# Two sets of buffers for the gathered rows, split loads of the first head, and one cast moved to ScalarE

### What does this kernel compute?

```python
h = tok_embedding(x)
h = h + attn0(layernorm(h))            # softmax(q k^T * 16**-0.5) v; k and v from a latent of 64
h = h + moe(layernorm(h))              # 8 experts, the two best of each token, weighted
h = h + attn1(layernorm(h))            # softmax(q k^T / 16**-0.5 + alibi) v
h = h + fp4_mlp(layernorm(h))          # operands rounded to FP4 in blocks of 16
```

### What does the change do?

A second index tile and four more homes for gathered rows let chunk n+2 be fetched while chunk n+1 is in use; gathers 0 and 1 are issued at the start. The cast that makes the second bf16 part becomes a ScalarE copy, and VectorE's two subtractions stand apart in its order; in A the values are kept ahead of the keys' last subtraction. The first head's loads are split: queries by SyncE before chunk 4's stores, keys by ScalarE, the rest after the stores. The second head's loads come a chunk later. The first head's row maxima are placed before the last store of keys.

```diff
         if shares:
             slots, weight, slot_out = shares
-            which = sb("which", [128, CHUNK * 2], I32)
-            got = [(q_rows[2], k_rows[2])[s // 2][:].bitcast(F32)[:, s % 2 * 512:s % 2 * 512 + 512
-                                                                 ].rearrange("p (k d) -> p k d", k=2) for s in range(CHUNK)]
+            which = [sb(f"which{c}", [128, CHUNK * 2], I32) for c in range(2)]
+            homes = [(t[:].bitcast(F32), at) for t, at in ((q_rows[2], 0), (q_rows[2], 512), (k_rows[2], 0), (k_rows[2], 512),
+                                                           (low_half[2], 0), (low_half[2], 512), (low_half[2], 1024))]
+            homes.append((out_n[1][:], 0))
+            got = [t[:, at:at + 512].rearrange("p (k d) -> p k d", k=2) for t, at in homes]
             a, b, var, root, inv_root = (sb(n, [128, CHUNK], F32) for n in ("a", "b", "var", "root", "inv_root"))
...
-            gathered = sem("gathered", lasting=True)
+            gathered = [sem(f"gathered{c}", lasting=True) for c in range(2)]
             added_share = sem("added_share")
...
+        def keys_of(h, first, last):
+            return parts_k[first:last, bass.ds(h.n, 1), :, :].rearrange("c a d n -> c (a d) n")
+
+        def load_queries(eng, h):
+
+            D = HEAD_DIM
+            for rows, at in ((q_rows[h.slot], 0), (low_half[h.slot][:, 0:SEQ], 64)):
+                for first, copies, part in ((0, 2, 0), (2 * D, 1, 1)):
+                    eng.dma_start(rows[at + first:at + first + copies * D, :],
+                                  parts_q[part, bass.ds(h.n, 1), :, :].to_broadcast([copies, D, SEQ])).then_inc(loaded_max[h.slot], 16)
+                if bias_rows:
+                    eng.dma_start(rows[at + KX:at + KX_ALL, :], bias_rows[0][bass.ds(h.n, 1), :, :].rearrange("a d n -> (a d) n")
+                                  ).then_inc(loaded_max[h.slot], 16)
+
+        def load_keys(eng, h):
+
+            D = HEAD_DIM
+            k, k_low = k_rows[h.slot], low_half[h.slot][:, SEQ:].rearrange("p (a n) -> p a n", n=512)
+            odd_blocks = lambda x: x.rearrange("d (m t n) -> d m t n", t=2, n=512)[:, :, 1, :]
+            for at, first, last in ((0, 0, 2), (2 * D, 0, 1)):
+                eng.dma_start(k[at:at + (last - first) * D, :], keys_of(h, first, last)).then_inc(loaded_max[h.slot], 16)
+            for at, part in ((64, 0), (64 + D, 1), (64 + 2 * D, 0)):
+                eng.dma_start(k_low[at:at + D, :, :], odd_blocks(parts_k[part, h.n])).then_inc(loaded_max[h.slot], 16)
+            if bias_rows:
+                eng.dma_start(k[KX:KX_ALL, :], bias_rows[1][h.n]).then_inc(loaded_max[h.slot], 16)
+                eng.dma_start(k_low[64 + KX:64 + KX_ALL, :, :], odd_blocks(bias_rows[1][h.n])).then_inc(loaded_max[h.slot], 16)
+
...
             def load(h):
...
+                load_queries(sp, h)
+                load_keys(sp, h)
+                load_rest(h)
+
+            def load_rest(h):
+
+                q, k, D = q_rows[h.slot], k_rows[h.slot], HEAD_DIM
                 if h.n < 4:
                     sp.wait_ge(ones_ready, h.n + 1)
                 for at, part in ((KX_ALL, 1), (KX_ALL + D, 0), (KX_ALL + 2 * D, 2)):
-                    sp.dma_start(q[at:at + D, :], rows_of(parts_q, part, 1)).then_inc(loaded[h.slot], 16)
+                    sp.dma_start(q[at:at + D, :], parts_q[part, bass.ds(h.n, 1), :, :].to_broadcast([1, D, SEQ])
+                                 ).then_inc(loaded[h.slot], 16)
                 for at, first, last in ((KX_ALL, 1, 3), (KX_ALL + 2 * D, 0, 1)):
-                    sp.dma_start(k[at:at + (last - first) * D, :], keys_of(first, last)).then_inc(loaded[h.slot], 16)
+                    sp.dma_start(k[at:at + (last - first) * D, :], keys_of(h, first, last)).then_inc(loaded[h.slot], 16)
...
             for n in range(CHUNKS):
                 if n == CH:
-                    for x in range(2):
-                        sp.wait_ge(stored[x], 48 * CH)
-                    load(Head(0, 0))
-                for x in range(2):
-                    store(x, n)
+                    sp.wait_ge(stored[0], 48 * CH)
+                    load_queries(sp, Head(0, 0))
+                store(0, n)
+                if n == CHUNKS - 1:
+                    place_max(Head(0, 0))
+                store(1, n)
                 if n == CH:
-                    load(Head(0, 1))
+                    load_rest(Head(0, 0))
+                if n == CH + 1:
+                    load_queries(sp, Head(0, 1))
+                    load_keys(sp, Head(0, 1))
+            load_rest(Head(0, 1))
             for x in range(2):
                 sp.wait_ge(stored[x], 48 * CHUNKS)
             sp.wait_ge(rows_normed, CHUNKS)
             load(Head(0, 2))
-            place_max(Head(0, 0))
...
             def gather(n):
 
-                pool.wait_ge(added_share, n * CHUNK * 2)
-                nc.gpsimd.tensor_copy(which[:], slots[:, n * CHUNK:(n + 1) * CHUNK, :].rearrange("p a k -> p (a k)"))
+                if n >= 2:
+                    pool.wait_ge(added_share, (n - 1) * CHUNK * 2)
+                nc.gpsimd.tensor_copy(which[n % 2][:], slots[:, n * CHUNK:(n + 1) * CHUNK, :].rearrange("p a k -> p (a k)"))
                 pool.drain()
                 for s in range(CHUNK):
                     for k in range(2):
-                        nc.gpsimd.indirect_dma_start(got[s][:, k, :], None, slot_out, bass.IndirectOffsetOnAxis(
-                            ap=which[:, s * 2 + k:s * 2 + k + 1], axis=0)).then_inc(gathered, 16)
+                        nc.gpsimd.indirect_dma_start(got[n % 2 * CHUNK + s][:, k, :], None, slot_out, bass.IndirectOffsetOnAxis(
+                            ap=which[n % 2][:, s * 2 + k:s * 2 + k + 1], axis=0)).then_inc(gathered[n % 2], 16)
 
             nc.gpsimd.nop().then_inc(normed, 2)
             if shares:
                 gather(0)
+                gather(1)
...
             if shares:
-                for n in range(1, CHUNKS):
+                for n in range(2, CHUNKS):
                     gather(n)
...
+            def second_part(x, n):
+                act.wait_ge(split[x], n * 3 + 1)
+                if n:
+                    act.wait_ge(stored[x], n * 48)
+                nc.scalar.copy(part(x, 1), left[x]).then_inc(split[x], 1)
+
...
                 if latent:
                     bank, out = wait_filled(n, "lat")
                     nc.scalar.activation(lat, bank[0:LATENT, :], ACT.Identity, bias=bias_l).then_inc(out, 1)
+                second_part(0, n)
                 if n < CHUNKS - 1:
                     copy_rows(n + 1)
+                if n == CH:
+                    act.wait_ge(stored[1], 48 * CH)
+                    load_keys(act, Head(0, 0))
                 copy_out_qk(1, n)
+                second_part(1, n)
                 if shares and n < CHUNKS - 2:
                     take_root(n + 2)
                 if not latent:
...
             def add_shares(n):
 
-                dve.wait_ge(gathered, (n + 1) * CHUNK * 32)
+                dve.wait_ge(gathered[n % 2], (n // 2 + 1) * CHUNK * 32)
                 for k in range(2):
                     for s in range(CHUNK):
                         t = n * CHUNK + s
                         if k:
                             dve.wait_ge(added_share, n * CHUNK * 2 + s + 1)
-                        nc.vector.scalar_tensor_tensor(row(t), got[s][:, k, :], weight[:, t:t + 1, k], row(t), ALU.mult, ALU.add
+                        nc.vector.scalar_tensor_tensor(row(t), got[n % 2 * CHUNK + s][:, k, :], weight[:, t:t + 1, k], row(t), ALU.mult, ALU.add
...
-            def split_rest(x, n):
+            def take_off(x, n):
 
                 for f in range(HALVES):
                     unit = f"{'qk'[x]}{f}"
                     dve.wait_ge(drained[units.bank(n, unit)], units.round(n, unit))
                 nc.vector.tensor_tensor(left[x], whole[x], part(x, 0), ALU.subtract).then_inc(split[x], 1)
-                dve.wait_ge(split[x], n * 3 + 1)
-                if n:
-                    dve.wait_ge(stored[x], n * 48)
-                nc.vector.tensor_copy(part(x, 1), left[x]).then_inc(split[x], 1)
+
+            def take_off_again(x, n):
+
                 dve.wait_ge(split[x], n * 3 + 2)
                 nc.vector.tensor_tensor(part(x, 2), left[x], part(x, 1), ALU.subtract).then_inc(split[x], 1)
 
...
             for n in range(CHUNKS):
                 maxima(early_pairs(n, 0))
-                split_rest(0, n)
+                take_off(0, n)
                 maxima(early_pairs(n, 1))
                 if shares and n < CHUNKS - 2:
                     add_shares(n + 2)
+                take_off_again(0, n)
                 maxima(early_pairs(n, 2))
-                split_rest(1, n)
+                take_off(1, n)
                 maxima(early_pairs(n, 3))
+                if latent:
+                    keep_values(n)
+                take_off_again(1, n)
```

(2 more changed lines are left out.)

### What did one profiled run look like?

How to read it: one execution, slowest core, us unless ns; L and a number is a source line. 1 busy time by engine, 2 the same in 40 slices (tenths; PEclk the granted TensorE clock), 3 DMA queues, 4 the chain that set the end, 5 groups by cost and what they waited for, 6 DMA issues and landing times. The chain is left out here.

```text
span 4344.1 us, 88211 instructions
## 1 busy us (share of the span) xinstructions
PE 4017.8 (92%) x34676; PEld 1883.7 (43%) x34676; DVE 3251.8 (75%) x4059; ACT 2706.4 (62%) x5251; POOL 435.5 (10%) x793
## 2 busy tenths in 40 slices
PE   7789999999999976999999567999999999998898
PEld 5323333333333346788888332333333333333565
DVE  6789999999999835222222477999999999993998
ACT  4368888888888840333333225888888888885111
POOL 4000000000000000111111420000000000000000
PEclk9789999999999995999999788999999999999999
DMA  3311111111111020555555331111111111101000
GB/s 108 101 50 38 35 43 36 38 41 33 42 39 34 23 66 30 215 196 197 195 197 196 93 120 47 36 45 37 40 44 34 44 42 35 46 21 54 10 13 16
DMA packets 171178, 296.64 MB, mean 68 GB/s; under 512 B 74467, under 2 KB 126646, under 8 KB 165334
## 3 DMA queue, kind: packets, MB, share of 16 engines
q1 hardware_dynamic: 156118, 155.55, 12.2%
q0 software_dynamic: 14720, 136.33, 8.8%
HBM read 238.66 MB, written 52.30 MB: 67 GB/s over the span
## 5 line engine op out<-in xcount | busy, mean ns | idle before, releaser
L1115 DVE TENSOR_REDUCE A_tile_max<-A_ps_max 128x1 f32<-128x1024 f32 x1024 | 1204.7, 1218 | 125.6 <-PE A_ps_max L926 96.4
L1115 DVE TENSOR_REDUCE B_tile_max<-B_ps_max 128x1 f32<-128x1024 f32 x1024 | 1204.6, 1218 | 124.9 <-PE B_ps_max L926 98.1
L1093 ACT ACTIVATE B_probs<-B_ps_s 128x512 f32<-128x512 f32 x2048 | 1110.2, 596 | 200.0 <-PE B_ps_s L944 178.1
L1093 ACT ACTIVATE A_probs<-A_ps_s 128x512 f32<-128x512 f32 x2048 | 1110.2, 596 | 199.7 <-PE A_ps_s L944 177.8
L944 PE MATMUL B_ps_s<-B_q_rows,B_k_rows 105*32 105x512 bf16 x8192 | 628.6, 382 | 17.8 <-ACT B_probs L1093 10.3
L944 PE MATMUL A_ps_s<-A_q_rows,A_k_rows 99*32 99x512 bf16 x8192 | 628.6, 382 | 16.8 <-ACT A_probs L1093 10.3
L958 PE MATMUL B_ps_o<-B_probs,B_v_ones 128*32 128x512 f32 x4096 | 533.1, 595 | 10.1 <-ACT B_out_t L1099 6.9
L958 PE MATMUL A_ps_o<-A_probs,A_v_ones 128*32 128x512 f32 x4096 | 533.1, 595 | 10.1 <-ACT A_out_t L1099 7.3
L1760 DVE SCALAR_TENSOR_TENSOR Me_prod<-Me_ps_h,Me_wts,Me_gated 128x256 f32<-128x256 f32 (+3 forms) x301 | 130.6, 438 | 523.4 <-ACT Me_gated L1730 505.3
L924 PE MATMUL B_ps_max<-B_k_rows,B_q_rows 54*128 54x512 bf16 x1024 | 397.2, 433 | 37.5 <-DVE B_tile_max L1115 34.6
L924 PE MATMUL A_ps_max<-A_k_rows,A_q_rows 48*128 48x512 bf16 x1024 | 400.4, 437 | 30.8 <-DVE A_tile_max L1115 25.5
(11 more groups left out here) (339 smaller groups left out, 3410.8 us busy)
## 6 DMA issues: line engine op xcount, KB each, us to landing
A_q_rows<-A_parts_q SPq DMA_DIRECT2D x128, 64.0 KB
A_k_rows<-A_parts_k SPq DMA_DIRECT2D x64, 128.0 KB
A_spread<-A_all_inv SPq DMA_DIRECT2D x128, 64.0 KB, 2.0
B_q_rows<-B_parts_q SPq DMA_DIRECT2D x128, 64.0 KB
B_k_rows<-B_parts_k SPq DMA_DIRECT2D x64, 128.0 KB
B_spread<-B_all_inv SPq DMA_DIRECT2D x128, 64.0 KB, 2.0
M_slot_out<-Me_outs SPq DMA_DIRECT2D x28, 256.0 KB
A_parts_q<-A_low_half SPq DMA_DIRECT2D x24, 256.0 KB, 2.6
```

Of the source, the lines that this page charges most:

```text
L1093: nc.scalar.activation(probs[:, n % PROBS, :], ps_s[bank_turn(h, n) % 3][:], ACT.Exp, scale=scale).then_inc(exp_done, 1)
L1115: nc.vector.tensor_reduce(tile_max[:, h.slot % 2, n // QB, n % QB // MW:n % QB // MW + 1], ps_max[p % 2][:].rearrange("p a n -> p (a n)"), ...
```

### How fast was the old version?

| | |
|---|---|
| time, median of 3 runs | 4344.9 us (4344.08 to 4345.63) |
| profiled execution, its own time | 4345.83 us |
| its span | 4344.1 us |
| busy in the span | PE 92%, DVE 75%, ACT 62%, POOL 10% |
| 100 to 150 us (A, chunks 2 to 4) | PE 41.50, DVE 37.55, ACT 25.45 us busy; granted clock 1.00 |
| 150 to 235 us (A, chunks 5 to 7) | PE 59.79, DVE 66.50, ACT 18.96 us busy; granted clock 0.64 |
| 2430 to 2540 us (B, chunks 0 to 4) | PE 67.71, DVE 70.73, ACT 32.90, POOL 53.20 us busy; granted clock 0.78 |
| 2540 to 2600 us (B, chunks 5 and 6) | PE 39.32, DVE 51.28, ACT 13.53 us busy; granted clock 0.77 |

### Faster or slower?

The edit saved 1.3% of the run time.

The changed kernel takes 4288.94 us (median of 4 runs, 4287.47 to 4289.68) against 4345.26 us before (4344.08 to 4345.86): ratio 0.987, 95% interval 0.9853 to 0.9887, or 56.3 us less. The profiled execution took 4289.68 us, its span is 4287.9 us. The next table cuts both spans at the same points: VectorE's first subtraction of a chunk's queries, VectorE's first add of gathered rows in B, the last row maxima before the first scores, and the first score.

What follows compares the result with a forecast made beforehand. After the gather waits, VectorE's own work, some 15 us a chunk, and the round over TensorE and ScalarE were to bind. Gains of 27 + 9 + 12 + 4 = 52 us gave 4293 us, range 4270 to 4318.

Steps and rivals of the forecast that it cites:

- 12 for the first scores: Before each layer's first scores: row maxima placed earlier end TensorE's idle time, 6 us a layer, 12 in all.
- The gather's term: Second layer's projections: two buffer sets remove 33 us of VectorE's gather waits; other limits then bind, so 27 us counted.
- The loads' term: Head loads sharing the chunk stores' queue: two queues and earlier places return about 6 us in first layer, 3 in second.
- The casts' term: Projections: casts leaving VectorE free 11 us a layer, mostly returning as waits for ScalarE; 4 us for both layers.
- the other side: In-order ScalarE holds next rows and keys, adds 3 us to 16 chunks, eats gather's gain: 4355 us; unlikely, slower 0.03.

### Why the sum held though its largest term did not

The forecast was 52 us, made of 27 for the gather, 9 for the loads, 12 for the first scores and 4 for the casts; measured were 56.3. That the total is so close is luck, since two errors of opposite sign met: the stretch with the gather became 13.1 us shorter, 13.9 less than forecast, and the first layer's chunks became 13.5 us shorter beside what the loads gave, where the sum had at most the casts' 4.

The main cause of the gain, and the largest of the parts that were undone one by one, is that TensorE no longer stands idle before the first scores. Before, it stood 6.54 us in the first layer and 7.48 in the second, because the row maxima were placed in the keys only after a whole head's loads. This step was right, and its 12 us measured 14.0. But it is worth more in the changed kernel than it took from the one before: with the placing alone put back, the idle time is 13.67 and 14.24 us, and the kernel takes 4315.7 us for 4288.9. In the new order on VectorE the last keys are stored nearer to the end of the maxima, in the first layer 8.8 us ahead of it for 13.4, and the old placing stands behind that store. Nearly half of the gain thus needs this one move of a few lines.

The gather's term is the step that failed. The prediction held that with two buffer sets a gather has about two periods to land, so that VectorE's own work, some 15 us a chunk, would bind. GpSimd's drain between the copy of the indices and the transfers waits until the gather before has landed: each of the gathers for chunks 4 to 7 began 1.07 us after that. So the gathers stayed one after the other, at 15.9 to 16.3 us a chunk, and the stretch from the first add to chunk 4's queries became 13.1 us shorter (104.31 to 91.18), not 27. With one buffer set put back alone it takes 102.27 us. With all indices copied once and one drain ahead of everything, the transfers followed each other, a chunk took 14.6 to 15.0 us, the stretch 82.78 us, and the kernel 4275.6 us. So a bound near the forecast's 15 us was there, behind another one that the prediction had not seen; but VectorE's own work is 12.4 us of it, and most of the rest are its waits for ScalarE.

The loads' term was right in its sum, if not in its parts of 6 and 3 us: 4.4 us in the first layer between chunk 4's and chunk 5's queries and 4.6 in the second, where the gather has a share; with the old loads alone those steps go back to 22.57 and 26.19 us. The keys go out on ScalarE's queue, and ScalarE's wait for the store of queries fell from 13.2 to 3.3 us. The Trainium skill (DMA: Bandwidth & Descriptors, Issuing engines are not separate DMA queues) says that DMAs from several engines run on the same 16 DMA engines, and that issuing from more than one saves only the time on the sequencer. The trace is in line with the second half: in the old places SyncE issued the first head's loads from 136.95 to 145.30 us and the next store of queries behind them, and in the changed kernel that store began at 136.11, which is 9.2 us sooner, 2.1 of them from code ahead of this part.

The casts' term, 4 us, lies where the runs can't decide. With the casts alone back on VectorE the kernel takes 8.1 us more, the first layer's projections, up to the first score, 3.9 more and the second's 2.1 less; the first layer's chunks 5 and 6 step by 23.84 and 23.82 us, for 23.89 and 23.88, and 2.6 of the 3.9 lie behind chunk 7's queries.

Most of what came instead was not in the sum: the new order of VectorE's work. In the first layer's chunks 0 to 3, which take 42.12 us for 46.14, it is the place of the values: with the casts back on VectorE only that place differs from the kernel before, and they take 43.06 us; with the values put back behind the normalisation and the casts on ScalarE they take 51.99. This is also where the other side lay that the prediction feared, ScalarE in order holding later work behind each second part: it would have cost 5.9 us there, and the values' new place prevents it. The prediction put that side at 4355 us; its own terms, 3 us for each of 16 chunks and the gather's 27 given back, come to 4368.

From chunk 5 to the end of the maxima, 9.5 us in the first layer, the cause is only in part known. With the values alone put back the step from chunk 5 to chunk 6 is 26.41 us, near the 26.90 before, for 23.89; but the next step stays at 23.71, for 26.91 before. There the values' place does not make the gain, nor does the casts' engine (23.82 with the casts back), the loads (23.72) or the placing (23.43); the moved subtractions are left, which no run puts back. TensorE's granted clock is a rival: it was 0.66 in the two long steps from chunk 5 to chunk 6, 0.71 in the changed kernel, and 0.84 in the kernel with the placing put back, which took 21.69 us for it with the same code. No run parts the order from the clock.

### What carries over to other kernels?

Double buffers let transfers overlap the work of their reader, but not one another, when the engine that starts them waits for the last ones by itself: look, in the queue's own timeline, for a first transfer at a fixed distance behind a landing. Before an order is changed, ask which store or load at the end of the stage now comes later, and put what the next stage needs ahead of it. When a producer moves to an in-order engine, check what stands ahead of it there and which buffer that waits for.

### What was not expected of the hardware?

GpSimd's drain waits for indirect transfers that it has issued. From the copy of the indices to the first transfer it is 4.6 to 5.1 us in the second layer's gathers 4 to 7, with the gather before still under way, and 1.45 us in gather 2, where the one before had landed 3.2 us ahead of the copy. With one drain ahead of all gathers the transfers followed each other in 0.3 us.

The same code took different times at different granted clocks of TensorE: from chunk 4's queries to the first scores in the second layer 105.12 us at 0.81 in the changed kernel, and 99.69 at 0.85 in the one with the first layer's values put back. The Trainium skill (TensorE: Matmul & The Clock Gate, Part 1: The HAM clock gate) says that the point at which the clock changes its level varies from run to run. No run here shows it for one kernel traced twice; between these two kernels the stretch differs by 5.4 us.
